# Gated attention in a decoder layer: decays as a channel-wise prefix scan on VectorE, with a new order on all engines

## Chip, cores, metric
The kernel runs on one core of a Trainium2 chip. The metric is device time in microseconds of one execution, input in DRAM to output in DRAM.

## What is computed
One decoder layer on x of 32 sequences x 64 tokens x 256 channels: gated slot attention (16 heads of 128), cross attention, and a mixture of 8 experts. Only the first stage changes. Cut to what matters:

```python
h = layernorm(x)
q, k, v, w = (silu(causal_conv4(h @ W)) for W in (Wq, Wk, Wv, Ww))   # 16 heads x 128
w = l2norm(w)
g = log_sigmoid(h @ Wf1 @ Wf2)          # decay logits, one per token and channel m
beta = sigmoid(h @ Wb)
for t in range(64):                     # per sequence and head
    Sk = Sk * exp(g[t]) + k[t][:, None] * (beta[t] * w[t])[None, :]
    Sv = Sv * exp(g[t])[:, None] + (beta[t] * w[t])[:, None] * v[t][None, :]
    a = softmax(q[t] @ Sk / sqrt(128))
    o[t] = a @ Sv
x += (rmsnorm(o) * norm_w * sigmoid(h @ Wg1 @ Wg2 + bg2)) @ Wo
```

## The kernel before
The stage works in 64 units: 4 groups of 512 tokens (8 sequences), in each the 16 heads. The recurrence is done in closed form: with D the running sum of -log sigmoid along a sequence, `expDneg` = exp(D) multiplies w (`wdec`) and `expD` = exp(-D) multiplies the scores and the probabilities, and masked 64 x 64 products replace the loop over tokens. `decays_chan` (L535) makes D on TensorE: the logits of 128 tokens (`gtmp`) are the stationary operand and the constant matrix `span` the moving one, so that D is counted from the middle of a sequence and lands by channel in `bank4`. For that `decay_logits` (L578) makes the logits by token: `f1` (a copy of 512 columns of `f1T`, made on GpSimd by `keep_f1`) is stationary, four tiles, and the head's columns W_F2 move. A flag (`far`, from sums of the exponentials against e^70) chooses a general path afterwards (`gsa_general_block`) where D spreads too far.

Every engine has its own function `body(b, h, par, live, left)`, called once per unit in which steps of units b to b+3 stand in an order written out by hand; an engine executes its steps strictly in that order, and semaphores `S[...]` (counted by unit, `done(n)`) tie the steps together. The six PSUM banks `bank0` to `bank5` are shared by the steps of several units, so an order of the steps is also an order in which banks come free. `project` (L484) is a projection: six fp32r matmuls of 512 columns (high and low parts of weights and inputs). `tap` (ScalarE, L693) and three `conv` steps (VectorE, L866) make the short convolution out of the bank. `split_weights` (GpSimd) makes the high and low parts of the next head's weights, `split_inputs` those of the next group's x. ScalarE loads a function table twice per unit: one for SiLU and tanh, one for exp and ln. SyncE loads the weights of unit n+2 when unit n is through with its own.

The order on TensorE before, for body b: turn wdec and v (b+1), project k (b+2), score product (b+1), project q (b+2), turn score (b+1), turn o (b), gate product and decay product (b+2), project v (b+3), turn probs (b+1), output product (b), project w (b+3), probs x wdec (b+1), decay logits (b+3), key x query and sum of w squares (b+2), outputs (b+1).

Of the kernel before, what the change touches and what calls it, by code (L numbers as in the profile page):

```python
# [10 lines left out]
ALU = mybir.AluOpType  # L11
# [3 lines left out]
P = 128  # L15
# [3 lines left out]
H = 16  # L19
# [16 lines left out]
STEEP = 2.0 ** 60  # L36
HALVES = [T >> n for n in range(1, 7)]
# [60 lines left out]
def gsa_block(nc, sems, ins, x_view, x_all, xT_all, f1T, g1T, beta, Wo, cst, consts, far_flag):  # L98
# [5 lines left out]
    with ExitStack() as ctx:  # L104
# [6 lines left out]
        def sem(name):  # L111
# [19 lines left out]
        f1 = sb("f1_static", [P, G])  # L131
        gtmp = sb("gtmp", [P, G])
# [20 lines left out]
        l2eps = sb("l2eps", [P, 1])  # L153
        zeros = sb("zeros", [P, G], BF16)
        hbias = sb("hbias", [P, 1])
# [14 lines left out]
            "tensor": "wdecT vT xk scores xq scoreT oT gate_x dchan xv probsT wo xw pv gx att wsq o",  # L170
            "scalar": "ssq_s gexp_s lny_s rho_s gln_s tapq tapk probs_s ndecay_s decay_s tapv siluw_s "
                      "siluk_s siluq_s siluv_s gate_s lnw_s tapw rw_s",
            "vector": "convw1 wdec_tok_s convw2 v_tok_s o_tok_s score_s convw3 nmax_s o_chan_s convk1 "
                      "convq1 convk2 convq2 convq3 pdec_chan_s convk3 convv1 convv2 mix_s convv3 qk_s",
            "gpsimd": "total_s y_s Wo_high_s w_high_s w_low_s Wo_low_s hbias_s o_high_s o_low_s f1_s wdec_s "
                      "w2_s Zscaled_s Zeps_s coef_s x_high_s x_low_s",
# [3 lines left out]
        consts_set = sem("consts_set")  # L180
        group_out = sem("group_out")
# [103 lines left out]
        def _(pool):  # L285
# [4 lines left out]
            pool.memset(l2eps[:], L2EPS).then_inc(consts_set, 1)  # L290
            pool.memset(zeros[:], 0.0).then_inc(consts_set, 1)
# [3 lines left out]
            pool.wait_ge(consts_set, 8)  # L295
# [13 lines left out]
            def sum_extremes(n, par):  # L309
                pool.tensor_tensor(total[:], total[:], extremes[:], ALU.add).then_inc(S["total_s"], 1)  # L310
# [6 lines left out]
            def split_Wo_high(n, par):  # L317
                pool.tensor_copy(Wo_high[:], Wo[:, bass.ts(n % H, HID)]).then_inc(S["Wo_high_s"], 1)

            def split_weights(n, par):  # L320
                pool.tensor_copy(w_high[par][:], hw[par][:, 0:W_F2]).then_inc(S["w_high_s"], 1)
                pool.wait_ge(S["w_high_s"], done(n))
                pool.tensor_tensor(w_low[par][:], hw[par][:, 0:W_F2], w_high[par][:], ALU.subtract).then_inc(S["w_low_s"], 1)  # L323

            def split_Wo_low(n, par, alone=False):
                if alone:
                    pool.wait_ge(S["Wo_high_s"], done(n))
                pool.tensor_tensor(Wo_low[:], Wo[:, bass.ts(n % H, HID)], Wo_high[:], ALU.subtract).then_inc(S["Wo_low_s"], 1)

            def halve_bias(n, par):  # L330
                pool.wait_ge(weights_in[par], 16 * (n // 2 + 1))
                pool.tensor_tensor(hbias[:], hw[par][:, W_BIAS:W_BIAS + 1], half[:], ALU.mult).then_inc(S["hbias_s"], 1)

            def o_high_part(n, par):
                pool.wait_ge(consts_set, 9)
                pool.wait_ge(S["o_chan_s"], done(n))
                pool.tensor_copy(o_high[:], o_chan[:]).then_inc(S["o_high_s"], 1)

# [3 lines left out]

            def keep_f1(n, par, last=False):
                pool.wait_ge(consts_set, 9)
                pool.wait_ge(S["gx"], done(n - 1))
                cols = bass.ts(n // H, G)
                if last:
                    by_seq = "p (s t) -> p s t"
                    pool.tensor_tensor(f1[:].rearrange(by_seq, s=NS), f1T[:, cols].rearrange(by_seq, s=NS),
                                       ones[:].unsqueeze(1).broadcast_to([P, NS, T]), ALU.mult).then_inc(S["f1_s"], 1)  # L350
                else:
                    pool.tensor_copy(f1[:], f1T[:, cols]).then_inc(S["f1_s"], 1)

            def decay_w(n, par):
                pool.wait_ge(S["siluw_s"], done(n))
                pool.tensor_tensor(wdec[par][:], w[par][:], expDneg[:], ALU.mult).then_inc(S["wdec_s"], 1)  # L356

            def square_w(n, par):
                pool.tensor_tensor(w2[:], w[par][:], w[par][:], ALU.mult).then_inc(S["w2_s"], 1)
# [6 lines left out]

            def coefficients(n, par):
                pool.wait_ge(consts_set, 9)
                pool.wait_ge(S["rw_s"], done(n))
                pool.tensor_tensor(coef[:], rw[:], beta_of(n), ALU.mult).then_inc(S["coef_s"], 1)  # L370

            def group_start(g, last=False):
                if last:
                    return

                pool.wait_ge(consts_set, 9)
                pool.wait_ge(S["xq"], done(g * H - 1))
                split_inputs(g + 1, (g + 1) % 2)

            def body(b, h, par, live=LIVE, left=LIVE):  # L380
# [3 lines left out]
                if live > 2 and left > 1:  # L384
                    sum_extremes(b + 1, other)
                if live > 3:
                    sum_y(b, par)
                if left > 3:
# [1896 lines left out]
```

## Time and profile before
| | |
|---|---|
| median of 3 runs | 1746.07 us (1743.02 to 1746.33) |
| the profiled execution | 1744.12 us, span 1742.3 us |
| TensorE busy, in the span | 1640.5 us |
| VectorE busy | 1319.2 us |
| ScalarE busy | 1190.2 us |
| GpSimd busy | 766.4 us |
| mean granted clock of TensorE | 0.969 of full speed |

The attention stage fills the span up to about 1119 us; its steady part runs from about 91 to 1079 us. Busy time is a share of the span; a row of the timeline gives start, duration, engine, line, output and inputs, and in brackets the idle time before it with what ended it. fp32 matmuls appear as two rows each.

### The profile page before, as it was taken

To read this page: it belongs to the slowest core of one execution; us is meant where nothing else is said; L and a number is where in the kernel's file an instruction comes from. 1 tells how busy PE (TensorE), PEld (TensorE's weight loads), DVE (VectorE), ACT (ScalarE), POOL (GpSimd) and SP (SyncE) were. 2 spreads that over 40 slices of the span, in tenths; PEclk is the share of its full clock that TensorE was granted. 3 is DMA by queue.
4 is the path that set the end of the run, shared out by engine and by line. 5 is a ranking of instruction groups with operands and counts; after the bars stand their busy time and mean duration, and the time that the engine had idled before them with its cause. 6 is when DMAs were issued, how large, how long until landed. Compare 5 with 4: busy or idle time off the path is not lost. (4 is left out here: it accounts for less than half of the span.)

```text
span 1742.3 us, 41371 instructions
## 1 busy us (share of the span) xinstructions
PE 1640.5 (94%) x14763; PEld 1378.0 (79%) x14763; DVE 1319.2 (76%) x2368; ACT 1190.2 (68%) x3987; POOL 766.4 (44%) x1138
## 2 busy tenths in 40 slices
PE   5899999999999999999999999459999999998898
PEld 3688888888888888888888888347888888887686
DVE  4578888888888888888888888346777776775776
ACT  1568888878888878888888888256666666664210
POOL 3266666666666676666666675240110110110210
PEclk8899999999999999999999999669999999999899
DMA  3101011111111101101101110050000000000000
GB/s 139 32 31 46 30 46 46 36 40 46 33 43 46 46 30 46 46 30 46 46 32 46 46 42 20 10 208 1 2 0 0 0 0 0 0 0 1 10 16 24
DMA packets 16237, 59.33 MB, mean 34 GB/s; under 512 B 2105, under 2 KB 6337, under 8 KB 15169
## 3 DMA queue, kind: packets, MB, share of 16 engines
q1 hardware_dynamic: 16192, 58.76, 10.0%
q8 instruction: 25, 0.41, 0.1%
q14 instruction: 20, 0.16, 0.0%
HBM read 56.66 MB, written 2.10 MB: 34 GB/s over the span
## 5 line engine op out<-in xcount | busy, mean ns | idle before, releaser
L484 PE MATMUL bank<-x_high,w_high 128*128 (+1 forms) x512 | 220.9, 431 | 3.2 <-ACT gtmp L704 3.2
L484 PE MATMUL bank<-x_low,w_high 128*128 (+1 forms) x512 | 203.2, 397 | 0.0
L484 PE MATMUL bank<-x_high,w_low 128*128 (+1 forms) x512 | 202.8, 396 | 0.0
L866 DVE SCALAR_TENSOR_TENSOR w_chan<-bank,head_weights,w_chan 128x504 f32<-128x504 f32 (+2 forms) x192 | 139.8, 728 | 37.8 <-ACT w_chan L693 37.8
L356 POOL TENSOR_TENSOR wdec<-w_chan,expDneg 128x512 f32<-128x512 f32 x64 | 82.4, 1287 | 173.0 <-ACT w_chan L745 173.0
L323 POOL TENSOR_TENSOR w_low<-head_weights,w_high 128x1024 fp32r<-128x1024 f32 x64 | 153.9, 2404 | 5.2
L866 DVE SCALAR_TENSOR_TENSOR v_chan<-bank,head_weights,v_chan 128x504 f32<-128x504 f32 (+2 forms) x192 | 139.8, 728 | 5.9 <-ACT v_chan L693 3.5
L866 DVE SCALAR_TENSOR_TENSOR k_chan<-bank,head_weights,k_chan 128x504 f32<-128x504 f32 (+2 forms) x192 | 139.2, 725 | 4.5 <-ACT k_chan L693 4.5
L866 DVE SCALAR_TENSOR_TENSOR q_chan<-bank,head_weights,q_chan 128x504 f32<-128x504 f32 (+2 forms) x192 | 139.6, 727 | 2.3
L693 ACT ACTIVATE q_chan<-bank,head_weights 128x512 f32<-128x512 f32 x64 | 44.1, 689 | 126.5 <-PE bank L484 126.5
L484 PEld LDWEIGHTS bank<-x_high,w_low 128*128 128x128 f32 x512 | 97.4, 190 | 23.1
L484 PEld LDWEIGHTS bank<-x_high,w_high 128*128 128x128 f32 x512 | 98.5, 192 | 16.4 <-ACT gtmp L704 3.8
L1738 ACT CAST x_pc_high<-x_bank 128x256 fp32r<-128x256 f32 x64 | 23.9, 373 | 124.3 <-PE x_bank L1674 124.3
L484 PEld LDWEIGHTS bank<-x_low,w_high 128*128 128x128 f32 x512 | 98.6, 193 | 11.8
L1584 POOL COPY x_ctxg<-ctx_all 128x128 f32 (+1 forms) x16 | 4.7, 292 | 202.3 <-PE x_bank L1680 202.3
L729 ACT ACTIVATE probs<-bank,nmax 128x128 f32<-128x128 f32 x256 | 90.8, 366 | 3.1 <-DVE nmax L901 2.8
L535 PEld LDWEIGHTS bank<-cst,gtmp 128*128 128x128 f32 x512 | 67.2, 192 | 30.6 <-issue 30.6
L1785 DVE COPY x_q_chan<-x_bank 128x512 f32<-128x512 f32 x64 | 44.4, 693 | 54.9 <-PE x_bank L1636 54.9
L341 POOL TENSOR_TENSOR o_low<-o_chan,o_high 128x512 fp32r<-128x512 f32 x64 | 83.4, 1303 | 5.1
L1599 POOL COPY x_all<-x_x_new 128x256 f32 (+1 forms) x16 | 10.0, 625 | 167.5 <-DVE x_stats L1843 167.5
L794 ACT ACT_TABLE_LOAD x64 | 82.1, 1283 | 1.2
L800 ACT ACT_TABLE_LOAD x64 | 82.1, 1283 | 1.1
(248 smaller groups left out, 5550.1 us busy)
## 6 DMA issues: line engine op xcount, KB each, us to landing
head_weights<-in_w_heads SPq DMA_DIRECT2D x64, 648.5 KB, 3.9
x_all<-in_x SPq DMA_DIRECT2D x4, 512.0 KB, 8.6
Wo<-in_Wo SPq DMA_DIRECT2D x1, 2048.0 KB, 11.2
prep_raw<-in_xWq SPq DMA_DIRECT2D x2, 1024.0 KB, 6.8
prep_Wo<-in_xWo SPq DMA_DIRECT2D x2, 1024.0 KB, 9.8
experts<-in_experts SPq DMA_DIRECT2D x1, 2048.0 KB
out<-x_all SPq DMA_DIRECT2D x16, 128.0 KB, 1.7
prep_raw<-in_xWk SPq DMA_DIRECT2D x1, 1024.0 KB, 8.4
```

Source lines behind the costliest of these rows:

```text
L323: pool.tensor_tensor(w_low[par][:], hw[par][:, 0:W_F2], w_high[par][:], ALU.subtract).then_inc(S["w_low_s"], 1)
L341: pool.tensor_tensor(o_low[:], o_chan[:], o_high[:], ALU.subtract).then_inc(S["o_low_s"], 1)
L356: pool.tensor_tensor(wdec[par][:], w[par][:], expDneg[:], ALU.mult).then_inc(S["wdec_s"], 1)
L484: last = pe.matmul(bank[:], weights[par][:, cols], inputs[:, turn, kk, :], start=(kk + i == 0), stop=(kk == KH - 1 and i == 2))
L535: last = pe.matmul(pc(bank4, p), pc(gtmp, p), span, start=True, stop=True)
L693: act.activation(dst[:], bank[:], ACT.Copy, scale=weights[:, c:c + 1]).then_inc(S[step], 1)
L729: last = act.activation(pc(probs, p), pc(bank1, p), ACT.Exp, bias=nmax[:, p:p + 1], accum_out=Z[:, p:p + 1])
L794: act.preload_act_table_set("silu_and_others")
L800: act.preload_act_table_set("natural_log_exp_and_others")
L866: dve.scalar_tensor_tensor(out=d3[:, :, shift:T], in0=x3[:, :, 0:T - shift], scalar=weights[:, c:c + 1], in1=d3[:, :, shift:T], op0=ALU.mu ...
L1738: act.copy(pc_high[:, :, 1, :], bank1[:, 0:QH * T].rearrange("p (h t) -> p h t", h=QH)).then_inc(S["pc_late_s"], 1)
L1785: dve.tensor_copy(q[:], bank2[:]).then_inc(S["q_s"], 1)
```

## The change
D is made on VectorE by a prefix scan (`tensor_tensor_scan`) over the 512 columns of a channel; the multiplier tile `within` is 1 with a 0 at the first token of each sequence, so the sum restarts there. D now starts at the sequence's first token, and the exponentials carry a bias of +40 and -40 (`middle`). The logits are made by channel, in one matmul with 512 moving columns of `f1T`; exp and ln work in place in `bank5`. The decay product, `f1`, `gtmp` and `keep_f1` go. All engines get a new order, and the steps other banks (k and logits in bank 5, w in 3, q and wdec in 4, v, gate and the sum of w squares in 0, o and v turned in 2). Some waits change with it.

```diff
-            def decays_chan(n, par):
-                pe.wait_ge(S["convw3"], done(n))
-                pe.wait_ge(S["gln_s"], done(n))
-                for p in range(NP):
-                    last = pe.matmul(pc(bank4, p), pc(gtmp, p), span, start=True, stop=True)
-                last.then_inc(S["dchan"], 1)
+            def decay_logits(n, par):
+                pe.wait_ge(weights_in[par], 16 * (n // 2 + 1))
+                pe.wait_ge(S["convk3"], done(n - 1))
+                cols = bass.ts(n // H, G)
+                pe.matmul(bank5[:], hw[par][:, W_F2:W_F2 + P], f1T[:, cols], start=True, stop=True).then_inc(S["gx"], 1)
...
+            def sum_decays(n, par):
+                dve.wait_ge(S["gln_s"], done(n))
+                dve.tensor_tensor_scan(decay[:], within[:], bank5[:], 0.0, ALU.mult, ALU.add).then_inc(S["decays_s"], 1)
...
+            def exp_up(n, par):
+                act.wait_ge(S["decays_s"], done(n))
+                act.activation(expD[par][:], decay[:], ACT.Exp, bias=middle[:, 1:2], scale=-1.0, accum_out=extremes[:, 2:3])\
+                    .then_inc(S["decay_s"], 1)
...
             def project_k(n, par):
-                pe.wait_ge(S["lnw_s"], done(n - 1))
-                project(n, par, bank2, W_K, "xk")
+                pe.wait_ge(S["decays_s"], done(n))
+                project(n, par, bank5, W_K, "xk")
...
+            def project_v(n, par):
+                pe.wait_ge(S["lnw_s"], done(n - 1))
+                project(n, par, bank0, W_V, "xv")
...
             def sum_w(n, par):
+                pe.wait_ge(S["gate_s"], done(n))
                 pe.wait_ge(S["w2_s"], done(n))
-                pe.wait_ge(S["mix_s"], done(n - 1))
```

The new order, in `body` of each engine (the number is the unit):

- TensorE: project k (b+2), turn score (b+1), project w (b+3), turn o (b), project q (b+3), gate product (b+2), turn probs and v (b+1), decay logits (b+3), output product (b), probs x wdec (b+1), key x query, sum of w squares, turn wdec (b+2), project v (b+3), outputs (b+1), score product (b+2).
- ScalarE: exp(40 - D) (b+2), rho (b), exp(D - 40), tap k (b+2), exp of scores (b+1), tap w and q (b+3), table, SiLU of w, k, q, v and tanh (b+2), table, logarithm and exponential for the norm of w (b+2), exp and ln of the logits (b+3), tap v (b+3), squares of o (b+1).
- VectorE: v tap 1 (b+2), decayed score (b+1), v tap 2, o scaled (b), score maximum (b+1), v tap 3, k tap 1, o gated (b), k taps 2 and 3 (b+2), w and q tap 1 (b+3), decayed probs, v_tok (b+1), q 2, w 2, q 3 (b+3), masked qk (b+2), masked mix (b+1), w tap 3 (b+3), wdec_tok (b+2), scan (b+3).
- GpSimd: bias halved and weights split (b+3), y (b), o high (b), extremes (b+2), o low (b), Z squared (b+1), w squared, wdec (b+2), Wo split (b+1), coefficients (b+2).

## Rows read from the trace of the kernel before
**Rows 1.** The page's first part: busy us of each engine, share of the span, instructions.
```profile
PE 1640.5 (94%) x14763; PEld 1378.0 (79%) x14763; DVE 1319.2 (76%) x2368; ACT 1190.2 (68%) x3987; POOL 766.4 (44%) x1138
```

**Rows 2.** Busy time by stretch: PE, PEld, DVE, ACT, POOL, then clock, DMA share, GB/s.
```profile
0.00:50.00 50.00, 31.08 (x119) 21.63 (x120) 21.81 (x58) 11.58 (x25) 13.37 (x22) 0.86 0.33 121
...
100.00:300.00 200.00, 200.00 (x1921) 172.79 (x1920) 171.67 (x264) 167.99 (x476) 129.18 (x188) 1.00 0.13 41
```

**Rows 3.** TensorE's timeline in one unit: start, us, line, output and inputs, idle before.
```profile
618.47 1.02 PE L529 MATMUL bank<-g1T,head_weights 128*128 x2
619.33 1.05 PE L535 MATMUL bank<-cst,gtmp 128*128 128x128 f32 x8
620.14 0.48 PE L484 MATMUL bank<-x_high,w_high 128*128 x1
...
625.93 1.16 PE L578 MATMUL bank<-head_weights,f_static 128*128 128x128 f32 x8
627.02 0.69 PE L585 MATMUL bank<-q_chan,k_chan 128*64 128x64 f32 x16
...
628.10 1.16 PE L600 MATMUL bank<-v_tok,mix 128*128 128x128 f32 x8
629.09 0.60 PE L491 MATMUL bank<-cst,wdec 128*128 128x128 f32 x4
...
631.36 1.05 PE L507 MATMUL bank<-qk,wdec_tok 128*128 128x128 f32 x8
632.17 0.48 PE L484 MATMUL bank<-x_high,w_high 128*128 x1
...
633.64 0.60 PE L517 MATMUL bank<-cst,score 128*128 128x128 f32 x4
...
634.51 1.02 PE L529 MATMUL bank<-g1T,head_weights 128*128 x2
```

**Rows 4.** The same timeline, around a crossing of groups.
```profile
599.66 1.02 PE L529 MATMUL bank<-g1T,head_weights 128*128 x2
...
615.89 0.50 PE L484 MATMUL bank<-x_high,w_high 128*128 x1 [1.25 <-ACT gtmp L704]
```

**Rows 5.** VectorE's timeline, three passes back to back.
```profile
618.85 0.68 DVE L905 SCALAR_TENSOR_TENSOR o_chan<-gate,bank 128x512 f32<-128x512 f32 x1
619.44 0.73 DVE L866 SCALAR_TENSOR_TENSOR k_chan<-bank,head_weights,k_chan 128x504 f32<-128x504 f32 x1
620.09 0.73 DVE L866 SCALAR_TENSOR_TENSOR q_chan<-bank,head_weights,q_chan 128x504 f32<-128x504 f32 x1
```

**Rows 6.** VectorE's timeline in the prologue, a reciprocal.
```profile
39.43 0.56 DVE L839 RECIPROCAL beta<-beta_sum 128x64 f32<-128x64 f32 x1
```

**Rows 7.** ScalarE's timeline from the tap of v to the logarithm.
```profile
621.82 0.69 ACT L693 ACTIVATE v_chan<-bank,head_weights 128x512 f32<-128x512 f32 x1
...
626.61 1.28 ACT L800 ACT_TABLE_LOAD   x1
628.22 0.26 ACT L763 ACTIVATE lnw<-bank,l2eps 128x4 f32<-128x4 f32 x1 [0.32 <-PE bank L593]
```

**Rows 8.** GpSimd's timeline from the coefficient to the split weights.
```profile
629.40 0.20 POOL L370 TENSOR_TENSOR coef<-rw,beta 128x4 f32<-128x4 f32 x1 [2.14 <-ACT rw L771]
...
632.27 2.43 POOL L323 TENSOR_TENSOR w_low<-head_weights,w_high 128x1024 fp32r<-128x1024 f32 x1
```

**Rows 9.** The page's DMA issues: count, KB each, us to landing.
```profile
head_weights<-in_w_heads SPq DMA_DIRECT2D x64, 648.5 KB, 3.9
```

**Rows 10.** TensorE's timeline in the prologue.
```profile
56.72 3.70 PE L450 MATMUL outacc<-xT_all,Wf1g 128*128 128x512 f32 x8
```

**Rows 11.** ScalarE's timeline in the prologue.
```profile
57.14 0.26 ACT L763 ACTIVATE lnw<-bank,l2eps 128x4 f32<-128x4 f32 x1
```

**Rows 12.** TensorE's timeline in the epilogue.
```profile
1093.86 0.60 PE L491 MATMUL bank<-cst,wdec 128*128 128x128 f32 x4
...
1095.56 1.16 PE L507 MATMUL bank<-qk,wdec_tok 128*128 128x128 f32 x8 [0.67 <-DVE wdec_tok L877]
```

More of the change, by code:

```diff
@@ L548, in turn_probs, with turn_v @@
                 last.then_inc(S["probsT"], 1)
+            def turn_v(n, par):
+                pe.wait_ge(S["o_chan_s"], done(n - 1))
+                for p in range(NP):
+                    last = pe.transpose(pc(bank2, p), pc(v[par], p), ident)
+                last.then_inc(S["vT"], 1)
+            def decay_logits(n, par):
[3 more added lines that the diff above has]
+                pe.matmul(bank5[:], hw[par][:, W_F2:W_F2 + P], f1T[:, cols], start=True, stop=True).then_inc(S["gx"], 1)
             def project_out(n, par):
@@ L571, in probs_wdec @@
                 last.then_inc(S["pv"], 1)
-            def decay_logits(n, par):
-                pe.wait_ge(weights_in[par], 16 * (n // 2 + 1))
-                pe.wait_ge(S["f1_s"], done(n))
-                pe.wait_ge(S["convq3"], done(n - 1))
-                for p in range(NP):
-                    last = pe.matmul(pc(bank0, p), pc(f1, p), hw[par][:, W_F2:W_F2 + P], start=True, stop=True)
-                last.then_inc(S["gx"], 1)
             def key_query(n, par):
@@ L611, in body @@
                 other = 1 - par
-                if live > 2 and left > 1:
-                    turn_wdec(b + 1, other)
-                    turn_v(b + 1, other)
                 if live > 1 and left > 2:
@@ new lines, in scale_o, with score_max, conv_v3 @@
+            def scale_o(n, par):
+                dve.wait_ge(S["rho_s"], done(n))
+                dve.tensor_tensor(pairs(o_tok), pairs(bank2), over(rho[:]), ALU.mult).then_inc(S["o_tok_s"], 1)
+            def score_max(n, par):
+                dve.wait_ge(S["scoreT"], done(n))
+                dve.tensor_reduce(nmax[:], pairs(bank1), AX.X, ALU.max, negate=True).then_inc(S["nmax_s"], 1)
+            def conv_v3(n, par):
+                dve.wait_ge(S["convv2"], done(n))
+                conv(bank0, v[par], hw[par], 2, 3, "convv3")
@@ new lines, in conv_k1, with gate_o, conv_k2 @@
+            def conv_k1(n, par):
+                dve.wait_ge(S["tapk"], done(n))
+                conv(bank5, k[par], hw[par], 1, 1, "convk1")
+            def gate_o(n, par):
+                dve.wait_ge(S["oT"], done(n))
+                dve.scalar_tensor_tensor(out=o_chan[:], in0=gate[par][:], scalar=1.0, in1=bank2[:],
+                                         op0=ALU.add, op1=ALU.mult).then_inc(S["o_chan_s"], 1)
+            def conv_k2(n, par):
+                dve.wait_ge(S["convk1"], done(n))
+                conv(bank5, k[par], hw[par], 1, 2, "convk2")
```

455 lines of the change are left out of this document (210 added, 245 removed).

## The prediction
> **What bounds the kernel now.** I read the busy shares first: TensorE is busy 94% of the span, VectorE 76%, ScalarE 68%, GpSimd 44% [rows 1]. Shares average over three stages, so I took one stretch of the stage that changes: between 100 and 300 us TensorE is busy all 200 us at a granted clock of 1.00, which is its level of 2.4 GHz, while VectorE has 171.7, ScalarE 168.0 and GpSimd 129.2 [rows 2]. Then I read TensorE's timeline for one unit (one head of one group of 512 tokens). A slot below is the distance from the start of one row to the start of the next. The gate product recurs after 634.51 - 618.47 = 16.04 us, and hardly a row between them names idle time [rows 3]. So the attention stage is 64 units long, each as long as TensorE's own work, and every other engine has some 2 to 3 us of rest in it. A unit that crosses a group takes 618.47 - 599.66 = 18.81, 2.77 more, of which 1.25 is a wait on ScalarE [rows 4].
>
> **What leaves TensorE.** The decay product (L535) goes altogether: its slot is 620.14 - 619.33 = 0.81 us. The logit product (L578) changes from four stationary token tiles, a slot of 627.02 - 625.93 = 1.09, to one product with 512 moving columns. The gate product is that same form and takes 619.33 - 618.47 = 0.86, so 0.23 goes. Together 1.04: the work is 16.04 - 1.04 = 15.00 us a unit [rows 3]. Whether a slot changes because its neighbour does, I can only bound: four 128-column products take 0.81 behind a projection and 628.10 to 629.09 = 0.99 behind small ones [rows 3], so I keep plus or minus 0.2 for the order. Moving a product between banks is costed at nothing.
>
> **What VectorE gets.** Back to back, a tap of the convolution takes 0.65 and another 512-column pass 0.59 [rows 5]. Before: 12 x 0.65 + 9 x 0.60 = 13.2 us a unit. The scan is new and no row shows one. It reads two streams of 512 and writes one, as a plain pass does, so its floor is 0.60. The far end is RECIPROCAL, the slowest per element of the DVE rows that I saw: 0.56 for 64 elements [rows 6], 8.75 ns each, 4.5 us for 512. I take 1.2, near the floor, because a scan is an add and a multiply per element with a result carried to the next, and the tap rows show that two operations per element cost no more than 0.06 over one; the carry I allow to double it. VectorE then has 14.4 of 15.0 us.
>
> The Trainium skill (DVE: opcode table, instruction layouts, handler registers and perf-mode slots, 6. Datapath and trigger behaviour) says that the built-in scan carries its result backward through a flop and runs at half throughput. Worked out from it and the plain pass, an estimate: 1.1 to 1.2 us. That rule speaks against moving the sum here; no row of this trace can show it. With the floor of 0.6 or with this figure the forecast is the same, because neither reaches TensorE's period.
>
> **What ScalarE and GpSimd get.** ScalarE has the same activations; only destinations and order change (exp and ln in place in bank 5, the two decay exponentials out of SBUF). Nothing gained, nothing lost within 0.1. GpSimd loses the copy of f1. What matters is their order, so I walked the new body from the start of the key projection (0), with the slots of before: key projection to 1.47, score turned 1.91, w projection 3.38, o turned 3.81, q projection 5.28, gate 6.14, probs and v turned 6.9, logits 7.8, output product 9.3, probs x wdec 10.2, key x query 10.75, sum of squares 11.3, wdec turned 11.75, v projection 13.2, outputs 14.2, score product 15.0.
>
> The longest ring is this. The q projection ends at 5.28 and ScalarE's tap of q starts some 0.2 later, 5.48. From a tap to the end of the second table load are 626.61 + 1.28 - 621.82 = 6.07 us: a table load, four SiLU and the tanh lie between [rows 7]. So the logarithm of the sum of squares starts at 11.55 and ends 0.26 later at 11.8. The v projection is to go into the same bank 0 and waits for that, at 11.75 by TensorE's own count, with a weight load still to issue. It therefore starts at about 11.95, and the unit is 0.2 longer: **15.20 us**. In the kernel before, two turns and the wait for the last stood elsewhere and the logarithm's bank was not needed so early. Queued behind the waiting v projection are the outputs, the score product and the whole next body, so this wait is paid in full.
>
> The next waits all have cover. (a) Scan: logarithm 11.55, its exponential 11.9, exp of the logits 12.0, ln 12.75, scan 13.4 to 14.6; the key projection needs it at 15.2, so 0.6 is left, and the scan may take 1.8 before TensorE feels it. Behind the scan stand the first v tap and the decayed score (ends 0.8 of the next body, needed at 1.47). (b) Weights: the coefficient at 12.2, then GpSimd splits the next head's weights, ending about 629.40 to 632.27 + 2.43, less the steps that now stand behind it, 3.8 us after the coefficient [rows 8], at 16.0; the w projection needs them at 15.2 + 1.9 = 17.1. The sum y and through it the rho that VectorE needs stand behind the split: o is scaled by 1.6 to 2.3 of the next body and turned at 3.38. (c) VectorE's own order: key taps done 6.0 (logit product 6.9), v_tok 8.5 (9.3), q taps 10.4 (11.3). (d) The load of a head's weights is issued after the key taps, at 6, and is wanted at 12.3; the page gives 3.9 us to landing [rows 9].
>
> **Ends of the stage.** Group crossing, three times: GpSimd splits the inputs (as many elements as the weights, so some 3.6 us more [rows 8]) and, right behind them, the weights that TensorE now wants third in the body; w_low comes at about 20.1 against 18.3, plus the wait for VectorE's two adds behind the scan. I get 3.4 a crossing against 2.77: +0.6 x 3 = +1.8. Prologue: the v projection of unit 1 and the first score product now stand before TensorE turns to the second low-rank product, which had started at 56.72 [rows 10]; ScalarE's logarithm for unit 0 came at 57.14 [rows 11], and v, at the low clock of this stretch (0.86 on average in the first 50 us [rows 2]), and a score product take 3 us more. One q projection is also done a step earlier. I put +5, between 0 (all of it in gaps that exist) and +8. Epilogue: the turn of wdec and the score product of the last unit (1093.86 to 1095.56 and a slot [rows 12]) move into the body ahead, which itself has less in it: -4.6, between 0 and -6.
>
> **The sum.** 61 full bodies x (16.04 - 15.20) = -51.2; crossings +1.8; prologue +5; epilogue -4.6: together **-49**. The profiled execution of before took 1744.12 with a span of 1742.3, the rest being what lies around it; so the profiled one would be 1695. The median of the runs is 1746.07, 1.95 above the profiled one: **1697 us**. The two later stages run code that isn't touched and keep their time.
>
> **Rivals.**
> (A) The forecast: TensorE stays the bound at 15.0 to 15.4 a unit. 1685 to 1710.
> (B) A second ring binds. The candidate is GpSimd's: coefficient, split of weights, y, rho, scaled o, with ScalarE's exp and key tap queued behind rho. It has 1.1 us of slack at TensorE, and the taps of q and w follow it on ScalarE with 0.6. If semaphores and in-order waits eat that and 0.5 us more, a unit is 15.7: 61 x 0.5 = +30, 1728. For it: four engines now have 14 of 15 us or meet within 0.2 at the logarithm. Against it: none of the waits is beyond its cover in the walk.
> (C) Slower: the scan at the price of RECIPROCAL per element. It decides from 1.8 us on; at 2.65 the unit is back at 16.04 and at 4.5 it is 15.2 + 2.7 = 17.9: 1697 + 61 x 2.7 = 1862. For it: no row of a scan. Against it: RECIPROCAL iterates for each element, and a scan has two simple operations.
> (D) The change does something else: the scan makes a one-sided sum from the start of a sequence, shifted by 40, and the kernel has a general path that is taken if the sum of either exponential passes e^70. From the reference's inputs I worked out the largest sum of any channel: e^54.0 for the one, e^46.3 for the other. The path isn't taken; if it were, another attention stage of over 1000 us would follow, beyond 2700.
> (E) No gain: TensorE's order costs the 1.04 again in slots (product on product with weight loads not hidden, as the 0.99 against 0.81). 1740 to 1750. Against it: it would need five times the spread seen.
>
> **How the numbers follow.** A 0.70, B 0.18, C 0.05 (of which some between 1.8 and 2.6 us would still be a gain), D 0.01, E 0.06. The range holds A with both ends of the prologue, epilogue and order (1697 - 14 = 1683) and reaches to B (1728). A measurement of this kernel can tell about 0.2%, 3.5 us: faster 0.90, within 0.03, slower 0.07.
>
> **What would show it.** The gate product would recur after 15.2 us; L535's operation is gone; the logit product has two rows per unit instead of eight and a slot of 0.86; the scan's row reads 1.1 to 1.3; TensorE shows about 0.2 of idle before the v projection, released by the logarithm. Wrong would be: idle before the key projection released by the scan (C), before the w projection by the split weights or before the turn of o (B), or slots longer with no idle (E).

## The result and the profile after

The changed kernel takes 1687.61 us (median of 4 runs, 1684.42 to 1690.04) against 1745.62 us for the kernel before beside it: a ratio of 0.967, with an interval of 0.965 to 0.969. Faster by 58 us; 1697 was forecast, with a range of 1683 to 1728.

The profiled execution took 1686.59 us with a span of 1684.8. The page's first part, which answers to [rows 1]:

```profile
PE 1573.7 (93%) x13863; PEld 1289.2 (77%) x13867; DVE 1372.9 (81%) x2432; ACT 1224.8 (73%) x3987; POOL 716.6 (43%) x1078
```

TensorE has 67 us less to do and VectorE 54 more. Busy time by stretch, columns as in [rows 2]:

```profile
0.00:50.00 50.00, 31.84 (x107) 21.34 (x108) 24.39 (x62) 12.84 (x28) 13.34 (x26) 0.83 0.34 121
...
100.00:300.00 200.00, 196.43 (x1821) 163.51 (x1821) 189.28 (x287) 181.75 (x497) 128.94 (x185) 0.98 0.13 43
...
110.00:300.00 190.00, 190.00 (x1799) 158.54 (x1797) 184.03 (x280) 176.66 (x482) 123.59 (x180) 1.00 0.14 46
```

VectorE is busy for 189.3 of 200 us, where it was for 171.7. TensorE's 3.6 us of rest all lie before 110 us, at the end of the prologue; from there on it is busy throughout, as before, and VectorE for 97% of the time. TensorE's timeline over one unit, as in [rows 3]:

```profile
611.75 1.02 PE L512 MATMUL bank<-g1T,head_weights 128*128 x2
612.61 0.60 PE L517 MATMUL bank<-cst,probs 128*128 128x128 f32 x4
...
613.48 1.02 PE L530 MATMUL bank<-f1T,head_weights 128*128 x2
613.94 0.68 PE L536 MATMUL outacc<-Wo_high,o_high 128*128 128x256 f32 x1
...
617.91 0.66 PE L569 MATMUL bank<-cst,wdec 128*128 128x128 f32 x4
618.34 0.49 PE L480 MATMUL bank<-x_high,w_high 128*128 x1
...
619.83 1.05 PE L579 MATMUL bank<-v_tok,mix 128*128 128x128 f32 x8
...
626.66 1.02 PE L512 MATMUL bank<-g1T,head_weights 128*128 x2
```

The gate product (L512) recurs after 626.66 - 611.75 = 14.91 us, the next one after 15.07, and so on in turn, 14.99 on average in the first three groups; the last group has 14.91 throughout. There is no decay product. Nothing in the unit names idle time of TensorE. The scan and its neighbour on VectorE:

```profile
605.08 1.21 DVE L938 TENSOR_TENSOR_SCAN decay<-within,bank 128x512 f32<-128x512 f32 x1
606.21 0.72 DVE L847 SCALAR_TENSOR_TENSOR v_chan<-bank,head_weights,v_chan 128x504 f32<-128x504 f32 x1
```

Its row says 1.21 us and it holds its engine for 606.21 - 605.08 = 1.13.

Where the 57.5 us of span went, by the gate product's rows: it comes for unit 2 at 99.63 before and at 108.47 after, 8.84 later. From there to that of unit 63 are 985.01 us before and 921.68 after, 63.33 fewer. From there to the end of the stage it is 1.66 less, and the two later stages, whose code is the same, take 1.4 less.

### The profile page after: what moved, and what is told of

The parts are those of the page before. It is cut to its first block and busy times, and to the rows that moved or that the text cites. A ratio compares the mean times of both kernels' runs of the same rounds, so it can differ in the third digit from the quotient of the medians.

```text
span 1684.8 us, 39516 instructions
## 1 busy us (share of the span) xinstructions
PE 1573.7 (93%) x13863; PEld 1289.2 (77%) x13867; DVE 1372.9 (81%) x2432; ACT 1224.8 (73%) x3987; POOL 716.6 (43%) x1078
## 5 line engine op out<-in xcount | busy, mean ns | idle before, releaser
L480 PE MATMUL bank<-x_high,w_high 128*128 (+1 forms) x512 | 228.0, 445 | 11.4 <-POOL w_low L325 11.1
L480 PE MATMUL bank<-x_high,w_low 128*128 (+1 forms) x512 | 204.1, 399 | 0.0
L480 PE MATMUL bank<-x_low,w_high 128*128 (+1 forms) x512 | 203.2, 397 | 0.0
L335 POOL CAST o_high<-o_chan 128x512 fp32r<-128x512 f32 x64 | 39.1, 612 | 243.7 <-DVE o_chan L881 243.7
L480 PEld LDWEIGHTS bank<-x_high,w_high 128*128 128x128 f32 x512 | 98.5, 192 | 27.1 <-issue 13.4
L480 PEld LDWEIGHTS bank<-x_high,w_low 128*128 128x128 f32 x512 | 97.8, 191 | 23.2
L480 PEld LDWEIGHTS bank<-x_low,w_high 128*128 128x128 f32 x512 | 98.9, 193 | 12.3 <-issue 0.2
L536 PE MATMUL outacc<-Wo_high,o_high 128*128 128x256 f32 x256 | 97.8, 382 | 4.5 <-POOL o_low L343 4.5
L753 ACT ACTIVATE osq<-bank 128x128 f32<-128x128 f32 x256 | 67.4, 278 | 21.7 <-PE bank L579 21.7
L2106 DVE SCALAR_TENSOR_TENSOR x_all<-e_y,e_gates,x_all 128x256 f32<-128x256 f32 x128 | 61.8, 483 | 25.9 <-PE e_y L1968 22.0
L1776 DVE TENSOR_TENSOR x_k_tok<-x_bank,x_rr 128x512 f32<-128x512 f32 x64 | 44.3, 692 | 47.3 <-ACT x_rr L1717 47.3
```

What stands on the lines that cost most here:

```text
L480: last = pe.matmul(bank[:], weights[par][:, cols], inputs[:, turn, kk, :], start=(kk + i == 0), stop=(kk == KH - 1 and i == 2))
L536: last = pe.matmul(outacc[p // 2][:, p % 2, :], pc(o_part, p), Wo_part[:], start=False, stop=False, skip_group_check=True)
L753: last = act.activation(pc(osq, p), pc(bank2, p), ACT.Square, accum_out=ssq[:, p:p + 1])
L1776: dve.tensor_tensor(heads(k_tok), heads(bank0), over(rr[:, 0:QH], P), ALU.mult).then_inc(S["k_tok_s"], 1)
L2106: dve.scalar_tensor_tensor(out=xp, in0=y[n % RING][:, e, :], scalar=gates[g % 2][:, p, which:which + 1], in1=xp, op0=ALU.mult, op1=ALU.add ...
```

## Experiments

Three questions were open: whether TensorE or something that ties it to ScalarE sets 14.91; how much cover the scan has on VectorE; and whether the new order of the engines, the larger part of the diff, was needed. Every ratio below is to the kernel before on the same chip.

### The scan as a plain pass

```diff
-dve.tensor_tensor_scan(decay[:], within[:], bank5[:], 0.0, ALU.mult, ALU.add)
+dve.tensor_tensor(decay[:], within[:], bank5[:], ALU.mult)
```

The decays aren't summed here.

> The changed kernel with a plain multiply of 512 columns in the scan's place, so that the decays aren't summed: VectorE has 0.53 us less in each unit. Theory 1, TensorE's own slots (14.92) set the unit: it stays at 14.91, and only the units of 15.07 may come down; span 1680 to 1685. Theory 2, VectorE, busy 95% of the stage, sets it: 61 x 0.5 = -31, span about 1654.

1685.98 us, ratio 0.967 (0.966 to 0.969). The units stay at 14.91 and 15.07 us with 0.5 us less on VectorE. So the scan is fully covered.

### One more pass on VectorE

```diff
+dve.tensor_tensor(spare[:], within[:], bank5[:], ALU.mult)
 dve.tensor_tensor_scan(decay[:], within[:], bank5[:], 0.0, ALU.mult, ALU.add)
```

> The changed kernel with one more plain pass of 0.60 us ahead of the scan, its result unused. By the walk of the prediction the scan may take 1.8 us before TensorE feels it: 1.13 + 0.60 = 1.73, so nothing changes, span 1685. By the sum of VectorE's slots (14.6 a unit, 15.2 with the pass) it becomes the bound: +0.28 x 61 = +17, span about 1702. If VectorE is the bound already, +0.60 x 61 = +37, span about 1721.

1705.84 us, ratio 0.978 (0.976 to 0.980). The units alternate between 15.25 and 15.43 us, 15.34 on average. TensorE's timeline, key x query (L555) and the key projection (L481) in turn:

```profile
645.31 0.69 PE L555 MATMUL bank<-q_chan,k_chan 128*64 128x64 f32 x16
...
650.34 0.50 PE L481 MATMUL bank<-x_high,w_high 128*128 x1
...
660.56 0.69 PE L555 MATMUL bank<-q_chan,k_chan 128*64 128x64 f32 x16
...
665.78 0.49 PE L481 MATMUL bank<-x_high,w_high 128*128 x1 [0.26 <-DVE decay L940]
```

and VectorE's, masked qk and the scan:

```profile
646.04 0.69 DVE L922 TENSOR_TENSOR qk<-bank,scaled_causal 128x512 f32<-128x512 f32 x1 [0.37 <-PE bank L555]
...
649.07 1.21 DVE L940 TENSOR_TENSOR_SCAN decay<-within,bank 128x512 f32<-128x512 f32 x1
...
661.29 0.69 DVE L922 TENSOR_TENSOR qk<-bank,scaled_causal 128x512 f32<-128x512 f32 x1 [0.24 <-PE bank L555]
```

The time is near the 1702 us expected for the sum of VectorE's slots, but that sum is not what binds. It is 14.6 + 0.6 = 15.2 us, and VectorE still stands idle for 0.37 and 0.24 us ahead of masked qk. What binds is a ring through both engines: 0.73 us from key x query to masked qk, 3.03 through VectorE's order to the scan (the new pass is in it), 1.27 from the scan's start to the key projection, and 10.22 of TensorE's own order to the next key x query. Together that is 15.25, the unit. The next unit has 1.45 for the 1.27, which makes 15.43. Without the pass the same ring has 14.74 on average, under the 14.99 of the changed kernel: the cover for work added ahead of the scan is some 0.25 us.

### A short instruction ahead of the logarithm on ScalarE

```diff
+act.activation(spare[par][:], root_eps[:], ACT.Exp, scale=-0.5)
 act.wait_ge(S["wsq"], done(n))
```

> The changed kernel with one tiny activation of 4 columns more ahead of the logarithm of the sum of squares, 0.1 to 0.2 us on ScalarE. Theory 1, the ring of q projection, ScalarE and v projection has no cover left (the v projection starts 0.05 us behind the logarithm's end): +0.12 x 61 = +7, span about 1692, and the v projection shows the wait. Theory 2, ScalarE with 1.3 us of rest in a unit hides it: 1685.

1689.84 us, ratio 0.969 (0.967 to 0.971). The time alone can't be told from the changed kernel's, and 1.7 of the 2.2 us by which the profiled span is longer lie in the second crossing of groups, which takes 20.12 us here for 18.44, at a mean granted clock of 0.92 (the last section comes back to it). The units tell: those of 14.91 become 15.00, those of 15.07 stay. The ring through ScalarE has next to no cover in the first kind; in the second another wait hides it.

### The gate product on half its columns

```diff
-pe.matmul(bank0[:], hw[par][:, W_G2:W_G2 + P], g1T[:, cols], ...)
+pe.matmul(bank0[:, 0:G // 2], hw[par][:, W_G2:W_G2 + P], g1T[:, cols], ...)   # cols: half as many
```

Half of the gate's columns are left out.

> The changed kernel with the gate product on half of its columns (the other half of the gate is taken from what the bank held, so the outputs' gate is wrong there): TensorE has 0.43 us less a unit, 14.49. The gate lies beside ScalarE's stretch between the q and the v projection. Theory 1, that ring (q projection, tap, table, SiLU, tanh, table, logarithm, v projection) is as long as TensorE's own order: 8.32 us of TensorE from the v projection to the end of the next q projection and 6.59 through ScalarE give 14.91 whatever the gate costs, and the v projection shows 0.4 us of wait; span 1682 to 1686. Theory 2, TensorE's slots alone set the unit and VectorE's 14.6 come next: 61 x 0.3 = -19, span about 1666.

1685.89 us, ratio 0.966 (0.965 to 0.968). TensorE has 0.43 us less in each unit and the units stay at 14.91 and 15.07. TensorE's waits between 100 and 1000 us (waiter, releaser: us, times, longest):

```profile
PEld bank L480 <- ACT lnw L731: 6.9, 31, 0.5
...
PE bank L530 <- DVE k_chan L847: 7.4, 22, 0.5
```

L480 is the v projection, L731 the logarithm. So 14.91 is not TensorE's work alone: the ring q projection, ScalarE, v projection gives the same number. The v projection does not show the 0.4 us of wait that was expected, though. In the units of 14.91 it starts some 0.59 us behind the turn of w instead of 0.44, which is 0.15 more; the rest is spent ahead of it, at the logit product (L530), which now waits for the last tap of k on VectorE.

### The old order of the engines with the scan

The kernel before, in its own order, with the logits by channel and the scan, and without the decay product and the copy of f1. The scan stands behind the gated output on VectorE:

```diff
 gate_o(b, par)
+sum_decays(b + 2, par)      # dve.tensor_tensor_scan(decay, within, gtmp, ...), gtmp in SBUF
 conv_k1(b + 2, par)
```

> The kernel before with its order and its banks, and only the scan put in: logits by channel in one product, the scan on VectorE behind the gating of o, no decay product, no copy of f1. TensorE's own slots are 15.0 us a unit, as in the changed kernel. Theory 1, the order matters: in the old order the scan's 1.2 us stand ahead of the k taps, and probs x wdec waits for the third k tap, which had some 0.1 us of cover; TensorE waits about 0.6 there, the unit is 15.6, 61 x 0.45 = -27, a span of about 1715. Theory 2, the leaving of the decay product is all: a unit of 15.0 to 15.1 and, with the old, shorter prologue and crossings, a span of about 1680, as fast as the changed kernel or faster.

Both missed: 1776.87 us, ratio 1.019 (1.018 to 1.021), slower than the kernel before. The unit is 16.52 us, though TensorE has 1.04 less to do than in 16.04. GpSimd's timeline showed something that neither theory had:

```profile
600.65 1.41 POOL L346 CAST o_high<-o_chan 128x512 fp32r<-128x512 f32 x1 [0.19 <-DVE o_chan L889]
602.15 1.28 POOL L350 TENSOR_TENSOR o_low<-o_chan,o_high 128x512 fp32r<-128x512 f32 x1
```

That cast takes 0.61 in the kernel before and in the changed one. VectorE's timeline at the same moment:

```profile
600.44 1.22 DVE L894 TENSOR_TENSOR_SCAN decay<-within,gtmp 128x512 f32<-128x512 f32 x1
```

The cast starts 0.21 into the scan and is 0.80 too long.

### The scan one step later

```diff
 gate_o(b, par)
-sum_decays(b + 2, par)
 conv_k1(b + 2, par)
+sum_decays(b + 2, par)
```

> The kernel with the old order and the scan, the scan moved one step back, behind the first k tap instead of behind the gating of o. In the first such kernel GpSimd's cast of o, which ran while VectorE scanned, took 1.41 us in place of 0.61, and it lies on the ring o gated, cast, low part, output product. Theory: a scan on VectorE holds up a cast on GpSimd; here the cast lies beside a tap, takes 0.61 again, and the ring falls by 0.8 from 16.53 to 15.7 at the least, with the third k tap and the probabilities still late: 15.7 to 16.0, span about 1735. Rival: the cast is slow for another reason and stays at 1.4, or the ring isn't the bound: 16.5 a unit, span about 1772.

1780.43 us, ratio 1.021 (1.019 to 1.023), the unit still 16.52. The cast is back at 0.61, but all instructions of one tile, by kind (min/median/max in ns), say who pays instead:

```profile
L350 POOL TENSOR_TENSOR o_low<-o_chan,o_high x64: 1263/2072/2079, 104.4 to 1148.5; 128x512 fp32r<-128x512 f32 x64
```

The subtraction behind the cast now takes 2.07, not 1.30. The scan had moved and its harm had moved with it, to the next link of the same chain. TensorE's timeline shows who waits:

```profile
605.79 0.39 PE L541 MATMUL outacc<-Wo_high,o_high 128*128 128x256 f32 x1 [0.58 <-POOL o_low L350]
```

From the maximum over the turned scores (601.55 on VectorE) through the gated output, cast and subtraction to this product are 4.24 us, and from here TensorE's own order takes 12.31 to the next maximum at 618.10: 16.55, this unit (they lie between 16.51 and 16.56). Without the 0.77 the same chain has some 15.75, which stayed under the 16.04 of the kernel before.

### The changed kernel with the logits in SBUF

```diff
-act.activation(bank5[:], bank5[:], ACT.Ln, bias=1.0)
+act.activation(logits[:], bank5[:], ACT.Ln, bias=1.0)
-dve.tensor_tensor_scan(decay[:], within[:], bank5[:], 0.0, ALU.mult, ALU.add)
+dve.tensor_tensor_scan(decay[:], within[:], logits[:], 0.0, ALU.mult, ALU.add)
```

> The changed kernel with one operand moved: ScalarE's logarithm writes the logits into SBUF and not back into their PSUM bank, so that the scan reads both of its operands from SBUF. In the two runs of the old order, whose scans read two SBUF operands, the GpSimd instruction that ran beside the scan took 0.80 us (the cast of the gated output, 1.41 instead of 0.61) and 0.78 us longer (the subtraction, 2.08 instead of 1.30). Theory P (GpSimd stands still while VectorE scans from two SBUF operands, and not while one of them is a PSUM bank): the low part of the weights, which starts 0.26 us into the scan here, goes from 2.40 to about 3.3 us; that is in the ring coefficient, weight split, y, rho, whose slack is nil in each second unit, so each of the 62 units gains 0.8 to 0.95 us: unit 15.85, time 1687 + 62 x 0.87 = about 1740 us. Theory Q (a scan slows the neighbour whatever its operands, and the weight subtraction was hit in the changed kernel too, or was never hit because it is long): the subtraction stays at 2.40 us, the unit at 14.99 and the time at 1687 us.

1727.40 us, ratio 0.990 (0.989 to 0.992): 40 of the 58 us are lost by where one operand lies. All GpSimd instructions of the weights' low part here:

```profile
L326 POOL TENSOR_TENSOR w_low<-head_weights,w_high x64: 2337/3200/3217, 10.3 to 1051.0; 128x1024 fp32r<-128x1024 f32 x64
```

and in the changed kernel, whose scan runs beside the same instruction:

```profile
L325 POOL TENSOR_TENSOR w_low<-head_weights,w_high x64: 2340/2400/2427, 10.1 to 1010.4; 128x1024 fp32r<-128x1024 f32 x64
```

Theory P holds: 0.80 us of standing still, and only if both of the scan's operands are in SBUF. The units are 15.54 and 15.86, mean 15.70 against 14.99. That is 0.71 and not 0.87, because 0.80 was lost and not up to 0.95, and some of it was covered.

### The old order with the scan reading PSUM

```diff
-act.activation(gtmp[:], gtmp[:], ACT.Ln, bias=1.0)
+act.wait_ge(S["convw3"], done(n))
+act.activation(bank4[:], gtmp[:], ACT.Ln, bias=1.0)     # now behind the tap of k
-dve.tensor_tensor_scan(decay[:], within[:], gtmp[:], 0.0, ALU.mult, ALU.add)
+dve.tensor_tensor_scan(decay[:], within[:], bank4[:], 0.0, ALU.mult, ALU.add)
```

> The old order with the scan behind the first tap of k, but the logarithm writes into the PSUM bank of the decay products (free in that order once w's last tap has read it) and the scan reads it there. Theory P: the split of the gated output on GpSimd is back at 0.61 + 1.30 us. What binds the old order is the ring turned score, its maximum, gated output, split on GpSimd, output product, and from there 12.10 us of TensorE's own order to the next turned score; outside TensorE's part it took 4.44 us (turned scores done at 601.35, output products from 605.79) and should take 3.65, so the unit falls from 16.52 to 15.75 and the time from 1780 to about 1780 - 62 x 0.77 = 1732 us. Theory R (VectorE's or ScalarE's own order binds, whatever GpSimd does): the unit stays near 16.5 and the time at 1775 to 1780 us.

1768.94 us, ratio 1.014 (1.013 to 1.016). GpSimd's part came as said (0.61 and 1.29), the time did not: the unit is 16.34, not 15.75. A second ring stood right behind the first. VectorE's timeline, a maximum, the scan, the last tap of k and the next maximum:

```profile
599.10 0.69 DVE L886 TENSOR_REDUCE nmax<-bank 128x4 f32<-128x512 f32 x1 [0.47 <-PE bank L511]
...
600.95 1.21 DVE L895 TENSOR_TENSOR_SCAN decay<-within,bank 128x512 f32<-128x512 f32 x1
...
605.36 0.71 DVE L851 SCALAR_TENSOR_TENSOR k_chan<-bank,head_weights,k_chan 128x488 f32<-128x488 f32 x1
...
615.43 0.69 DVE L886 TENSOR_REDUCE nmax<-bank 128x4 f32<-128x512 f32 x1 [0.46 <-PE bank L511]
```

and TensorE's:

```profile
606.12 0.66 PE L554 MATMUL bank<-pdec_chan,wdec 128*64 128x32 f32 x16 [0.49 <-DVE k_chan L851]
...
614.79 0.60 PE L511 MATMUL bank<-cst,score 128*128 128x128 f32 x4
```

From the maximum to the start of the last tap of k 6.26, then 0.76 to the product of probabilities and w, whose bank that tap has to leave, then 9.31 to the next maximum: 16.33 us. The kernel before had the same ring with no scan in it:

```profile
583.38 0.69 DVE L901 TENSOR_REDUCE nmax<-bank 128x4 f32<-128x512 f32 x1 [0.50 <-PE bank L517]
...
588.53 0.72 DVE L866 SCALAR_TENSOR_TENSOR k_chan<-bank,head_weights,k_chan 128x488 f32<-128x488 f32 x1
...
599.42 0.69 DVE L901 TENSOR_REDUCE nmax<-bank 128x4 f32<-128x512 f32 x1 [0.50 <-PE bank L517]
```

Its product started at 590.11. So 5.15 + 0.76 + (599.42 - 590.11) = 15.22 us: 0.82 of slack under 16.04, and the scan's 1.11 turns that into 16.33.

### w's projection ahead of the output products

```diff
+project_w(b + 3, other)
 project_out(b, par)
-project_w(b + 3, other)
```

> The kernel before this one with one more edit: TensorE's projection of w (1.40 us) is issued ahead of the output products and not behind them. Ring theory: TensorE now has 0.44 + 0.86 + 1.48 + 0.43 + 1.40 = 4.6 us of other work between the turned score and the output products, against 3.65 us that the gated output and its split need, so the stall is gone and the unit is TensorE's own sum in this order, 12.10 + 3.2 = 15.3 us: about 1732 - 62 x 0.45 = 1704 us. Should the time stay at that of the kernel before this one, the ring is not through the output products.

1769.59 us, ratio 1.015 (1.013 to 1.016), unit 16.33: nothing, as the last sentence of the expectation has it. It fits the ring through k's last tap, in which both stand on TensorE ahead of the product that waits: between 100 and 1000 us that product waits 30.5 us for the tap, where it was 26.0 in the run before.

### The scan ahead of the maximum

```diff
+sum_decays(b + 2, par)      # logits in SBUF
 score_max(b + 1, other)
 gate_o(b, par)
 conv_k1(b + 2, par)
-sum_decays(b + 2, par)
```

Against the run before, the logarithm is also back in SBUF, and ahead of the tap of q on ScalarE.

> The old order with w's projection ahead of the output products, and the scan (its logits in SBUF) moved on VectorE from behind the first tap of k to ahead of the maximum over the turned scores, where VectorE sat idle for 0.45 us per unit. Ring theory: what binds the old order is VectorE's stretch from that maximum to the last tap of k (7.03 us with the scan in it, 604 to 606.03 in the run before this one ends it) and TensorE's stretch from the product of probabilities and w, which waits for that tap, to the turned scores (9.3 us), together 16.34 us. Out of the stretch the scan costs only what it has beyond the idle time: 1.13 - 0.45 = 0.68 us, so the unit falls by about 0.45 us to 15.9 and the time from 1769.6 to about 1742 us. The scan now runs beside the weights' low part on GpSimd, which should take 3.2 us instead of 2.40; the split of the gated output behind it then starts 0.4 us later, and the output products have 0.9 us to spare. Rival (VectorE's sum of work binds, wherever the scan stands): 16.3 us per unit and 1769 us.

A clear miss: 1807.32 us, ratio 1.036 (1.035 to 1.038), unit 17.06. I had GpSimd pay, and this time VectorE paid first. VectorE's timeline (at a crossing; in plain units the scan's row reads 2.06):

```profile
654.21 2.10 DVE L894 TENSOR_TENSOR_SCAN decay<-within,gtmp 128x512 f32<-128x512 f32 x1
```

and GpSimd's:

```profile
652.84 2.38 POOL L332 TENSOR_TENSOR w_low<-head_weights,w_high 128x1024 fp32r<-128x1024 f32 x1
655.18 1.65 POOL L337 TENSOR_TENSOR Wo_low<-Wo,Wo_high 128x256 fp32r<-128x256 f32 x1
```

The weights' low part was under way when the scan came, and kept its 2.38 us; the scan stood for some 0.9 until its end and then ran; the subtraction after it then stood for 0.9 (1.65 for 0.73). So it is an exclusion in both directions, and who comes first finishes first. TensorE's waits between 100 and 1000 us name what binds:

```profile
PE bank L478 <- DVE o_chan L889: 90.0, 53, 2.1
```

The v projection waits for the gated output, which now stands behind the scan and the maximum, 1.69 us in a plain unit. The wait for k's last tap, 30.5 us in the run before, is named no more. So the scan did leave that ring, but with another in its place this run can't say what it was worth; the 16.33 rests on the sums above, which meet the measured unit within 0.01 us.

The Trainium skill (SBUF — State Buffer, SBUF: two separate sides) describes this as an exclusive lock on a port pair that VectorE and GpSimd share, taken by a VectorE operation "with two SBUF inputs" against a GpSimd instruction that reads SBUF, and held for the whole instruction. It names no scan there. These traces agree with it for the scan, in both directions.

### The input split behind y

At a crossing and ahead of the first group, GpSimd splits the inputs and then the weights that TensorE wants third in the body. Here the split of the inputs stands in the group's first unit behind the sum y, and GpSimd's waits for the last of the prologue stand where their data is used.

```diff
 sum_y(b, par)
+if split is not None:
+    split()                  # split_inputs(g), in a group's first unit only
 o_high_part(b, par)
```

> The changed kernel with two edits on GpSimd alone: the next group's inputs are split behind y of the group's first unit, where GpSimd has 3.8 us of rest, in place of ahead of the weights; and its waits for the last part of the preparation and for the scaled Wo stand at the steps that need them. Theory: the two crossings fall from 3.5 and 5.1 us over a plain unit to about 1.5 each (-5.6), the wait of 5.8 us for w_low before the first full body goes, and some 1.6 in the body ahead: -13, span about 1672. Rival: what stands behind (rho, the k tap, the outputs of the preparation) is late at the same places, and under 5 us come back: 1680 or more.

1671.21 us, ratio 0.958 (0.957 to 0.960), 16 us less than the changed kernel. The three crossings go from 20.03, 18.44 and 16.16 to 16.32, 16.31 and 16.17 us, and the gate product of unit 2 comes at 98.33, not 108.47. That is 3 us more than the theory's 13; the low clock behind two of the waits, told in the last section, went with them.

### GpSimd's order besides

```diff
-split_weights(b + 3, other)
+high_part(b + 3, other)
+coefficients(b + 1, other)
+low_part(b + 3, other)
 sum_y(b, par)
+split_Wo_high(b, par)
+split_Wo_low(b, par)
...
-split_Wo_high(b + 1, other)
-split_Wo_low(b + 1, other)
-coefficients(b + 2, par)
```

> The kernel of the run before with GpSimd's order changed too: the high part of the next weights ahead of the coefficients, the split of Wo behind y. w_low, y and rho come some 1.3 us earlier. Theory: the units of 15.07 us, in which VectorE waits for rho and TensorE for the low part of o, come down to 14.91 (some 22 units before the last group, -3.5), and the crossings lose 0.3 each: span about 1668. Rival: the 0.16 us are something else (registers at the head of the loop), and nothing changes against the run before.

1668.59 us, ratio 0.956 (0.955 to 0.958). Every unit but those that cross a group or end the stage is now 14.91 us: the 15.07 of each second unit was GpSimd's ring, coefficient, weights, y, rho, with the step from one round of its loop to the next in it. Against the run before, the two intervals of the ratio overlap; it is the units that show the gain. The crossings did not lose the 0.3 each that the theory had: they stay at 16.3. It is the best version: 19 us under the changed kernel, 76 under the one before.

## Why the prediction was right, and where its steps were off

**What leaves TensorE**: right. The unit in which no row names idle time is 14.91 against the 15.00 forecast, within its 0.2. One sign came otherwise: the logit product's slot is not 0.86 but 0.46 (613.48 to 613.94), with a first output product of 0.68 behind it. Rival E is out, since the slots did not grow, and so is D, since the time leaves no room for a second attention stage.

**The scan on VectorE**: the price was right, 1.13 to 1.21 us for 1.2. The Trainium skill's half throughput (DVE: opcode table, instruction layouts, handler registers and perf-mode slots, 6. Datapath and trigger behaviour) gave 1.1 to 1.2 as an estimate, and the trace agrees. Rival C is out. Its cover was wrong. By the walk "the scan may take 1.8 before TensorE feels it", and yet the run with one more pass, 1.73 in all, lost 0.35 in each unit. The waiter was the right one, the key projection. But in the changed kernel the scan starts only 1.54 us ahead of it (605.08 and 606.62), and by the rows of that run it needs 1.27 of this, of which 0.14 lie between the engine's release and the projection. So 0.27 was left and not 0.6: the unit had come out 0.29 shorter than the walk's, and the walk had put the hand-over at nothing.

**The ring through ScalarE**: the mechanism was right and its size off. 6.07 us from the tap of q to the end of the second table load was carried over from [rows 7]. ScalarE's timeline after:

```profile
611.95 0.69 ACT L676 ACTIVATE q_chan<-bank,head_weights 128x512 f32<-128x512 f32 x1
...
616.73 1.28 ACT L778 ACT_TABLE_LOAD   x1
618.03 0.26 ACT L731 ACTIVATE lnw<-bank,l2eps 128x4 f32<-128x4 f32 x1
```

That is 6.06. What was mis-sized lies ahead of it: the turns of the score and of o take 0.36 and 0.35 us where they stand ahead of a projection (608.09 to 608.45, 609.92 to 610.27), not the 0.44 and 0.43 of the walk, so that the tap of q starts 5.33 us after the key projection (606.62) and not 5.48. The v projection starts 0.31 after the logarithm (618.34), and TensorE's turn of w ahead of it has the slot of a turn, 0.43, as that of the probabilities has (612.61 to 613.04): both routes arrive together, and the penalty is 0.00, not 0.20. The forecast sign, 0.2 of idle time ahead of the v projection, is not there. With TensorE's own work 0.09 shorter this is the unit of 14.91 where 15.20 stood. That there is no slack either way is what the runs with half a gate product and with one more instruction on ScalarE show.

**GpSimd's ring**: I gave it 1.1 of slack at TensorE; in each second unit it binds by 0.15. So rival B's mechanism is there, at a tenth of the weight that would have made it the result. It is GpSimd's order that binds and not its load: the prediction gives every other engine 2 to 3 us of rest in a unit of 16.04, but GpSimd's 129.18 of 200 us in [rows 2] leave it 5.7. The mean of the 57 plain units is 14.98, and 61 x (15.20 - 14.98) = 13.4 us is the largest part of what was gained beyond the forecast.

**Crossings**: 3.4 each over a unit forecast; 5.1, 3.5 and 1.2 found (the third has no inputs left to split, and 1.0 stood there before, which I had not looked at). At the two with a split the mechanism was as said; 1.6 of the first one's 5.1 came on top of it, with the low clock told in the last section. TensorE's timeline at the second:

```profile
593.18 0.49 PE L480 MATMUL bank<-x_high,w_high 128*128 x1 [1.88 <-POOL w_low L325]
```

**Prologue**: +5 forecast, +8.84 found, outside the bound of 8, and the cause was another than I gave. Its TensorE part was near: the low-rank product of [rows 10], the third of four, starts at 60.96, 4.2 later. What set the end was GpSimd:

```profile
96.28 1.04 POOL L310 CAST x_high<-xT_all  x1 [10.73 <-DVE beta L820]
97.49 2.34 POOL L312 TENSOR_TENSOR x_low<-xT_all,x_high  x1 [0.17 <-POOL x_high L310]
...
103.33 0.20 POOL L330 TENSOR_TENSOR y<-ssq,Zeps 128x4 f32<-128x4 f32 x1
```

and on TensorE, the w projection and the busy time from there:

```profile
103.57 0.79 PE L480 MATMUL bank<-x_high,w_high 128*128 x1 [5.82 <-POOL w_low L325]
...
103.57:107.00 3.43, 3.43 (x11) 2.74 (x11) 2.57 (x4) 3.32 (x14) 0.00 (x0) 0.50 0.00 0
```

GpSimd waits for the end of the prologue ahead of a whole body of work that doesn't need it. TensorE stands 5.82 us for the low part of the weights and then runs at the lower of its levels (0.50) for 3.4 us. The sum y, on which the scaled o hangs, comes right behind the weights. I had counted the split of inputs at the crossings and forgotten it here; the run with the split behind y took all of it back and 1.3 more.

**Epilogue**: -4.6 forecast. The last distance between gate products is 13.45, 1.5 less than a unit, and behind it 1.66 went: -3.2.

**The sum**: units and crossings -63.3 + 1.5 = -61.8 where -51.2 + 1.8 = -49.4 stood; the ends 8.8 - 3.2 = +5.6 for +0.4; the later stages -1.4 for 0. Together -57.6 for -49. The terms erred in both directions, and the total came closer than they did.

**What I did not ask**: whether the new order was needed. I costed it as a ring of its own and not as what keeps others at bay. At each place tried in the old order the scan makes the kernel 1.4 to 3.6% slower than before. That order had 0.82 us of slack in one ring and 16.04 - 15.75 = 0.3 in another, and the scan takes 1.1 in the one and, reading SBUF, 0.8 in the other; ahead of the maximum it met a third. That no place would do is not shown. No run puts the scan between the last tap of k and the next maximum, outside the ring with 0.82, where VectorE in the kernel before stands idle for 0.53, 0.38 and 0.65 us (ahead of its rows at 626.05, 627.75 and 629.09), and none puts it ahead of the maximum with its logits in PSUM. Nor does any run have the new order without the scan, so what the order alone is worth stays open.

## What to carry to other kernels

Work that is moved to an engine with rest has to be placed in each ring that passes through it, not only in its sum: a ring with 0.8 us of slack will not hold 1.1, whatever the busy share says. When an operation with two operands is put on VectorE beside a busy GpSimd, look where both of them lie before choosing its place. And when one engine prepares data in order for another, put the waits for rare work (a group's inputs) behind the small step that others hang on.

## What the runs showed of the hardware that I had not expected

A scan from two SBUF operands and a GpSimd instruction exclude one another. GpSimd's cast went from 0.61 to 1.41 us, its subtractions from 1.30 to 2.07, from 2.40 to 3.20 and from 0.73 to 1.65, and the scan itself from 1.21 to 2.06, depending on who began first. With one operand in PSUM (1.21 in the changed kernel and in the old order) neither is touched.

A stall can cost more than itself. At the first crossing TensorE waits 1.87 us for the split weights, and some of the products behind it then run at the lower of TensorE's two levels, 1.2 GHz. TensorE's timeline of the changed kernel:

```profile
349.17 0.44 PE L480 MATMUL bank<-x_high,w_high 128*128 x1
...
349.83 0.63 PE L480 MATMUL bank<-x_high,w_low 128*128 x1
350.26 1.05 PE L502 MATMUL bank<-cst,o_tok 128*128 128x128 f32 x4
```

and the busy time of that stretch and of one around the second crossing, with the granted clock behind POOL's busy time:

```profile
348.00:353.00 5.00, 4.63 (x15) 3.78 (x16) 4.12 (x7) 3.78 (x14) 1.16 (x5) 0.66 0.00 0
...
590.00:597.00 7.00, 5.12 (x26) 3.90 (x25) 3.92 (x7) 3.71 (x15) 3.11 (x4) 1.00 0.00 0
```

Slots are 0.43 for 0.23 for some 3 us, at a mean clock of 0.66. At the second crossing the wait was 1.88 and the clock stayed at 1.00. The difference is the 1.6 us between the two crossings (20.03 and 18.44). The end of the prologue has it too: from the w projection to the gate product are 4.90 us, and 3.30 in the run with the split behind y, where TensorE doesn't stand there. So some 3.2 us of the changed kernel are the lower level behind two waits. It is not tied to a place: with the short instruction on ScalarE both crossings have it (20.10 and 20.12 us), with the logits in SBUF the second and not the first (21.05 and 19.46). What decides it, these runs don't show.

ScalarE's exponential of the decays over 512 columns takes 0.74 us where it took 0.59. Two things changed there, its source from PSUM to SBUF and the bias, which is now a tile (`middle`); no run parts them. I had costed both at nothing. No wait in the changed kernel names it.
